# Attention and expert FFN on eight cores: out product behind the scores, 22 warm-up products, w1's parts first on GpSimd, centring on VectorE

## The chip, the cores and the metric

The kernel runs on one Trainium2 chip, on all 8 of its cores, each with one eighth of the batch. The cores do not talk to each other. The metric is the device time of the slowest core, in microseconds (us). Each core has five engines with a queue of their own each: TensorE (PE), VectorE (DVE), ScalarE (ACT), GpSimd (POOL) and SyncE (SP), which here only issues DMAs. Every queue runs strictly in the order in which the code is written; engines meet at semaphores.

## The reference

Each core has one batch element x of 1024 tokens by 128 features. With LN for a layer norm, `attention` and `experts` stand for:

```python
# attention, on h = LN(x), 4 heads of 32, keys in 8 chunks of 128
scores = clip(q @ k.T / sqrt(32), -10, 10)
scores = where(adj == 0, -10, scores)
attn = softmax(scores, within each chunk of 128 keys)
ctx = sum over chunks of attn @ v
out = ctx @ Wo.T + bo + h
x = x + (out - mean) * rsqrt(var + eps) * gamma + beta
# experts, on t = LN(x): 8 experts of width 256, the best 2 weighted by a softmax
h = relu(t @ W1[e] + b1[e]);  y = h @ W2[e] + b2[e]
x = x + sum over e of combine[t, e] * y
```

## The kernel before

The queries of a core are two halves of 512 (`NQ`), the keys eight chunks of 128 (`TB`), so the attention runs over 16 steps g = 0 to 15: 0 to 7 for the first half of the queries, 8 to 15 for the second. Step g needs, one engine after the other:

- PE `scores` (L458), two heads at a time (pair 0 and 1) into the PSUM tile `scores`. Pair p of step g waits for `clip` of step g-1, pair p, which frees the bank.
- DVE `clip` (L854), one instruction per pair, against a bound made from `adj` (`make_bound`, L847, one instruction for two steps).
- ACT `exp` (L676), one per pair, to `probs`.
- PE `sums` (L477, to `pden`) and `context` (L486, to `pctx`), written two steps behind the scores. ACT `ln_sums` and `one_over_sums` turn the sums into `rden`.
- DVE `normalise` (L867), three steps behind, to `part_ctx` (two buffers), and POOL `add_context` (L324), which adds it to `ctxs`. `normalise` of a step waits for an older `add_context` to give its buffer back.

The loops `for i in range(G + ...)` on PE (L548), ACT (L737), DVE (L1008) and POOL (L392) hold these calls and, at certain i, single pieces of other work. Because a queue is in order, the place of such a piece decides what stands behind it when it waits. The pieces are:

- Ahead of the loops PE runs `WARM_UP` products of the identity (L529) until the first normed tokens come (`turn_x`, L430), then q and k of the first 512 tokens (`project`, L437), and turns the heads into `stack_q` and `stack_k` by 16 products (`turn_heads`, L447). Each q and k is kept as an upper part (ACT, `upper_part`, L662) and a lower part (DVE, `lower_part`, L827).
- k, v and q of the other 512 tokens are made within the first steps: k at i = 0, v at i = 1 and 2 (`project_v`, `copy_v`), q at i = 4. SP writes these k and q to DRAM and reads them back as stacks (`stack_end`, L251). Scores wait for them at step 4 (k) and step 8 (q).
- Behind `stack_end` of q, SP's queue has the loads of w2 in four pieces into `w_raw` (L269 to L273), each behind the POOL instructions that read w1 from the same place. POOL splits w1 (pieces 0 to 3) and w2 (4 to 7) into an upper and a lower part (`weight_parts`, L341; one tensor_scalar at L337, one tensor_tensor at L339). A w2 piece waits for its load.
- The first half of the queries goes on while the second is under way: PE `out_project(0)` (L497) needs the seventh and last `add_context` of the first half; DVE `residual(0)` and `stats2(0)` at i = 12; POOL `rstd_of` and `shift_of`; ACT `norm` (L696), four instructions; POOL `scale_and_add` (times gamma, plus x); DVE `stats3(0)` at i = 15; ACT `rstd_of`; DVE `norm3(0)` behind the loop; PE `turn_x2(0)`, ACT `copy_x2(0)`, PE `gates(0)`. Then come the experts of the first half (`up`, L569) while DVE picks the best two.

The second half of the queries is centred by DVE already before the change (`centre`, L897, and `norm2`, L905, among the experts of the first half).

## Time and profile before

| what | us |
|---|---|
| median of 3 runs (lowest 163.18, highest 164.22) | 163.4 |
| the profiled execution | 164.58 |
| its span on the slowest core (core 3), first to last instruction | 162.8 |
| the spans of the other seven cores | 158.3 to 162.0 |
| PE busy in that span | 130.3 (80%) |
| DVE busy | 123.5 (76%) |
| ACT busy | 103.9 (64%) |
| POOL busy | 81.1 (50%) |

The rows further down are all of this profiled execution, and of core 3 where they name no other. In a row of the timeline stand the start, the time that the row covers (both us), the engine (a q behind its name is its queue, where DMAs are issued; PEld is the weight load), the line of the code, the operation, what is written and read, and the count; in brackets is how long the engine had been idle just before, and what released it. No engine is busy all the time, so what matters in each stage is which wait ends last.

### The profile page before, as it was taken

Reading aid. Unit: us, or ns where it says so; the run is one execution under the profiler, and the core shown is the slowest. Engines: PE = TensorE matmul, PEld = TensorE weight load, DVE = VectorE, ACT = ScalarE, POOL = GpSimd, SP = SyncE. Lnnn points to the kernel's source line nnn. Section 1 sums busy time; section 2 is a strip of 40 time slices with the busy share of each in tenths; the row PEclk is TensorE's granted clock in tenths of the full one; section 3 lists DMA queues with packets and bytes.
Section 4 is the critical chain, followed back from the end, with each engine's and each line's share of the span. In section 5 each row is a group of like instructions: output and inputs, shape, how many; then the busy total and the mean of one; then the engine's idle time right before and its main releaser. Section 6 shows DMA issues by size and latency. Waiting matters only on the chain.

```text
span 162.8 us, 2084 instructions; the slowest of 8 cores (158.3 to 162.8 us)
## 1 busy us (share of the span) xinstructions
PE 130.3 (80%) x646; PEld 76.5 (47%) x646; DVE 123.5 (76%) x216; ACT 103.9 (64%) x169; POOL 81.1 (50%) x79
## 2 busy tenths in 40 slices
PE   5479876599779999197957796992796699999992
PEld 5346644033223332062321275781684567787860
DVE  0567859677699899329967775999799936999991
ACT  3125566848478998705799745847586477867841
POOL 7101907800390899920984450664396263335580
PEclk9956999969999999959999999999599789999998
DMA  4799986700389300000000000291000039300001
GB/s 111 136 311 356 306 310 193 199 7 0 129 194 177 150 0 0 0 2 0 4 0 0 0 0 4 32 311 50 2 0 0 0 25 297 135 2 0 0 2 64
DMA packets 6555, 14.29 MB, mean 88 GB/s; under 512 B 752, under 2 KB 1408, under 8 KB 6416
## 3 DMA queue, kind: packets, MB, share of 16 engines
q1 hardware_dynamic: 6256, 13.68, 28.6%
q10 hardware_dynamic: 288, 0.48, 1.6%
q8 instruction: 5, 0.08, 0.3%
q14 instruction: 6, 0.05, 0.1%
HBM read 12.55 MB, written 1.61 MB: 87 GB/s over the span
## 4 chain that ended last, share of the span: by engine, by line
PE 34%; DVE 24%; issue 12%; POOL 10%; ACT 9%; DMA 9%; SPq 0%; ACTq 0%; DVEq 0%; POOLq 0%
PE scores L583 8%; PE pden L616 5%; POOL ctxs L332 5%; DMA w_raw<-in_w 5%; DVE clipped L863 4%; ACT probs L681 3%; PE pden L619 3%; DMA xall<-in_x 3%; DVE weighted L1051 3%; PE scores L473 2%; POOL w_lo L339 2%; PE pden L483 2%; DVE xall L912 2%; PE pctx L493 2%; DVE x L921 2%
## 5 line engine op out<-in xcount | busy, mean ns | idle before, releaser
L681 ACT ACTIVATE probs<-clipped 128x1024 f32<-128x1024 f32 x32 | 33.7, 1054 | 19.1 <-DVE clipped L863 18.8
L863 DVE SCALAR_TENSOR_TENSOR clipped<-scores,adj 128x1024 f32<-128x1024 f32 x32 | 37.7, 1213 | 8.5 <-PE scores L473 8.1
L418 POOL TENSOR_TENSOR hid_lo<-weighted,hid_hi 128x512 fp32r<-128x512 f32 x21 | 29.7, 1426 | 27.2 <-ACT hid_hi L776 27.2
L332 POOL TENSOR_TENSOR ctxs<-ctxs,part_ctx 128x512 f32<-128x512 f32 x14 | 19.2, 1369 | 24.5 <-DVE part_ctx L878 24.4
L473 PE MATMUL scores<-stack_q,stack_k 128*128 128x512 f32 x64 | 23.4, 468 | 5.6 <-DVE clipped L863 5.1
L768 ACT ACTIVATE relu<-scores,consts 128x512 f32<-128x512 f32 x32 | 20.2, 684 | 5.3 <-PE scores L583 5.3
L473 PEld LDWEIGHTS scores<-stack_q,stack_k 128*128 128x128 f32 x64 | 11.2, 205 | 21.2 <-DVE clipped L863 17.6
L483 PE MATMUL pden<-probs,ones 128*32 128x512 f32 x128 | 17.8, 630 | 2.9 <-ACT lnden L688 2.9
L493 PE MATMUL pctx<-probs,v 128*32 128x512 f32 x128 | 16.8, 594 | 2.6 <-ACT v L673 2.0
L776 ACT ACTIVATE hid_hi<-weighted 128x512 fp32r<-128x512 f32 x32 | 18.4, 632 | 0.5 <-DVE weighted L1051 0.4
L1051 DVE TENSOR_TENSOR weighted<-relu,spread 128x512 f32<-128x512 f32 x24 | 16.3, 726 | 0.2 <-ACT relu L768 0.2
L1059 DVE TENSOR_TENSOR hid_lo<-weighted,hid_hi 128x512 fp32r<-128x512 f32 x11 | 13.9, 1273 | 2.4 <-ACT hid_hi L776 2.2
L583 PE MATMUL scores<-x_hi,w_hi 128*128 128x512 f32 x32 | 13.6, 424 | 0.0
L583 PE MATMUL scores<-x_lo,w_hi 128*128 128x512 f32 x32 | 13.1, 411 | 0.0
L583 PE MATMUL scores<-x_hi,w_lo 128*128 128x512 f32 x32 | 13.1, 410 | 0.0
L878 DVE TENSOR_TENSOR part_ctx<-pctx,rden 128x512 f32<-128x512 f32 x14 | 9.5, 684 | 2.4 <-issue 1.4
L616 PE MATMUL pden<-hid_hi,w_hi 128*128 128x512 f32 x32 | 11.3, 438 | 0.0
L339 POOL TENSOR_TENSOR w_lo<-w_raw,w_hi 128x512 fp32r<-128x512 f32 x8 | 10.6, 1327 | 0.7
L619 PE MATMUL pden<-hid_lo,w_hi 128*128 128x512 f32 x32 | 10.8, 408 | 0.1
L616 PE MATMUL pden<-hid_hi,w_lo 128*128 128x512 f32 x32 | 10.5, 410 | 0.0
L493 PEld LDWEIGHTS pctx<-probs,v 128*32 128x32 f32 x128 | 4.1, 112 | 13.3 <-issue 7.7
L337 POOL TENSOR_SCALAR w_hi<-w_raw 128x512 fp32r<-128x512 f32 x8 | 5.4, 676 | 9.4 <-DMA w_raw<-in_w 9.4
(143 smaller groups left out, 202.6 us busy)
## 6 DMA issues: line engine op xcount, KB each, us to landing
adj<-in_adj SPq DMA_DIRECT2D x8, 512.0 KB, 12.0
spread<-comb_rows_dram SPq DMA_DIRECT2D x12, 256.0 KB, 6.4
w_raw<-in_w SPq DMA_DIRECT2D x1, 1024.0 KB, 15.5
stack_k<-qk_parts SPq DMA_DIRECT2D x4, 256.0 KB, 4.5
stack_q<-qk_parts SPq DMA_DIRECT2D x4, 256.0 KB, 4.7
w_raw<-in_w SPq DMA_DIRECT2D x4, 256.0 KB, 7.6
xall<-in_x SPq DMA_DIRECT2D x2, 256.0 KB, 5.7
out_dram<-lnden SPq DMA_DIRECT2D x4, 128.0 KB, 1.8
```

Source lines behind the costliest of these rows:

```text
L332: pool.tensor_tensor(ctxs[qc][:, :], ctxs[qc][:, :], part_ctx[g % 2][:, :], ALU.add).then_inc(s_add, 1)
L418: pool.tensor_tensor(hid[n % HIDS][1][:, k, :], act_m[n % HIDS][:, k, :], hid[n % HIDS][0][:, k, :].bitcast(F32), ALU.subtract).then_inc(( ...
L473: q = pe.matmul(sc[pair][:, i, :], stack[1][:, h, P * k:P * (k + 1)], stack[0][:, h, QC * qc:QC * (qc + 1)], start=True, stop=True)
L483: q = pe.matmul(pden[DH * h:DH * (h + 1), :], ones[:, :], probs[g % 3][:, h, :], start=True, stop=True)
L493: q = pe.matmul(pctx[g % 2][DH * h:DH * (h + 1), :], v[:, k, DH * h:DH * (h + 1)], probs[g % 3][:, h, :], start=True, stop=True)
L583: q = pe.matmul(sc[n % 2][:, k, :], w[:, e, cols], x[:, :], start=(at == 0), stop=(at == 2))
L616: pe.matmul(pden[:, :], w[:, e, P * k:P * (k + 1)], hi[:, k, :], start=False, stop=False)
L681: act.activation(probs[g % 3][:, heads, :], clipped[g % 2][:, heads, :], ACT.Exp, scale=CLIP / HALF)\
L768: act.activation(act_r[n % 2][:, k, :], sc[n % 2][:, k, :], ACT.Relu, bias=b1[:, e * HC + k:e * HC + k + 1]).then_inc(s_relu, 1)
L776: act.activation(hid[n % HIDS][0][:, k, :], act_m[n % HIDS][:, k, :], ACT.Copy).then_inc(s_hh, 1)
L863: dve.scalar_tensor_tensor(out=clipped[g % 2][:, heads, :], in0=sc[pair][:, :, :], scalar=-HALF, in1=bound[:, qc, k, :].unsqueeze(1).to_br ...
L1051: dve.tensor_tensor(act_m[n % HIDS][:, k, :], act_r[n % 2][:, k, :], weight, ALU.mult)\
```

## The change

- `WARM_UP` goes from 10 to 22 products.
- ACT makes the upper part of k (second tokens) between the two `exp` of step 0, and no longer behind them; DVE makes the lower part between the two `clip` of step 1, where it stood behind those of step 0. The lower part of q goes in the same way from behind step 4 into step 5.
- Both `project_v` stand in step 1 of PE; ACT copies v's first part ahead of the second `exp` of step 1 and its second part right behind it, where that stood in step 2 behind `ln_sums(0)`.
- POOL splits all four pieces of w1 before its loop, ahead of every `add_context`. The pieces of w2 stand behind the `add_context` of i = 5 to 8 (numbers 2 to 5) where they stood ahead of those of i = 6 to 9 (numbers 3 to 6), so that the order of the two kinds among each other stays the same there. The parts of b2 and `pick_rows` are both at i = 9, ahead of the last `add_context` of the first half.
- PE's `out_project(0)` stands behind the scores of step 12 and ahead of `sums(10)`; before, it stood ahead of the scores of step 12. DVE's `residual(0)` and `stats2(0)` stand behind both `clip` of step 12 (before: between them).
- ACT's `norm` and POOL's `shift_of` are gone. DVE runs `centre(0)` (four instructions: minus the mean, times gamma) behind `stats2(0)`, and POOL's `scale_and_add` multiplies by `rstd2` where it multiplied by gamma.
- DVE's `stats3(0)` is one step sooner (behind both `clip` of step 14). ACT's `rstd_of` for it is ahead of `ln_sums(13)`, where it stood behind `one_over_sums(13)`. PE's `turn_x2(0)` and ACT's `copy_x2(0)` are ahead of `sums(14)` and `ln_sums(14)`; before, `turn_x2(0)` stood behind `context(14)`.
- `up` of the first expert of each half waits for the upper part of x2 at its start and for the lower part only at its third product.

```diff
-WARM_UP = 10
+WARM_UP = 22
...
             def scale_and_add():
...
                 pool.wait_ge(s_ctr, 1)
-                pool.tensor_tensor(block, block, row(R_GAMMA).unsqueeze(1).to_broadcast([P, TC, D]), ALU.mult)\
-                    .then_inc(s_gm, 1)
-                pool.wait_ge(s_gm, 1)
+                pool.wait_ge(s_r2, 1)
+                pool.tensor_tensor(block, block, rstd2[:, :].unsqueeze(2).to_broadcast([P, TC, D]), ALU.mult)\
+                    .then_inc(s_scaled, 1)
...
-                if 2 <= i < 2 + W_PIECES:
-                    weight_parts(i - 2)
-                if 6 <= i < 6 + W_PIECES:
-                    weight_parts(W_PIECES + i - 6)
...
+            for n in range(W_PIECES):
+                weight_parts(n)
+            for i in range(LAG_NORM + 1, G + LAG_NORM):
+                if i == 13:
+                    rstd_of(mv2[:, :, :], rstd2[:, :], s_mv2, 1, s_eps2, s_r2)
+                    scale_and_add()
+                add_context(i - LAG_NORM)
+                if 5 <= i < 5 + W_PIECES:
+                    weight_parts(W_PIECES + i - 5)
+                if i == 9:
...
+                if i == 9:
+                    pick_rows()
...
-                if i == 2:
                     project_v(1, pctx[0])
...
+                if i == 12:
+                    out_project(0)
+                if i == 16:
+                    turn_x2(0)
                 if i >= LAG_PV:
                     sums(i - LAG_PV)
                     context(i - LAG_PV)
-                if i == 11:
-                    out_project(0)
-                if i == 16:
-                    turn_x2(0)
...
                 if i < G:
                     exp(i, 0)
+                if i == 0:
+                    upper_part(1, 1, misc, 3)
+                if i == 15:
+                    rstd_of(mv3[:, :, :], rstd3[:, :], s_mv3, 1, s_eps3, s_r3)
+                if i == 1:
+                    copy_v(0, pctx[1], 4)
                 if i >= LAG_LN:
                     ln_sums(i - LAG_LN)
-                if i == 2:
-                    copy_v(1, pctx[0], 5)
-                if i == 13:
-                    norm(res, res, rstd2, shift2, s_sh2, s_ctr)
                 if i < G:
                     exp(i, 1)
-                if i == 0:
-                    upper_part(1, 1, misc, 3)
                 if i == 1:
-                    copy_v(0, pctx[1], 4)
+                    copy_v(1, pctx[0], 5)
...
                 clip(i, 0)
+                if i == 1:
+                    lower_part(1, 1, misc, 3)
+                if i == 5:
+                    lower_part(0, 1, misc, 4)
+                clip(i, 1)
                 if i == 12:
                     residual(0)
                     stats2(0)
-                if i == 15:
+                    centre(0)
+                if i == 14:
                     stats3(0)
-                clip(i, 1)
-                if i == 0:
-                    lower_part(1, 1, misc, 3)
-                if i == 4:
-                    lower_part(0, 1, misc, 4)
```

PE, around the out product of the first half (`ctxs0`), before: it stands between the products of step 9 and the scores of step 12.

```order
65 L483 MATMUL pden<-probs0,ones 32x512 x4
66 L493 MATMUL pctx1<-probs0,v 32x512 x4
67 L505 MATMUL misc<-consts,ctxs0 128x128 x4
68 L473 MATMUL scores0<-stack_q,stack_k 128x512 x2
69 L473 MATMUL scores1<-stack_q,stack_k 128x512 x2
```

PE at the same place of the changed kernel (`L493` is now the out product, `L461` the scores, `L471` and `L481` sums and context):

```order
66 L481 MATMUL pctx1<-probs0,v 32x512 x4
67 L461 MATMUL scores0<-stack_q,stack_k 128x512 x2
68 L461 MATMUL scores1<-stack_q,stack_k 128x512 x2
69 L493 MATMUL misc<-consts,ctxs0 128x128 x4
70 L471 MATMUL pden<-probs1,ones 32x512 x4
71 L481 MATMUL pctx0<-probs1,v 32x512 x4
```

The scores of step 12 went ahead of the out product; the sums and the context of step 10 stayed behind it.

POOL, from the last piece of w2 to x plus the normed rows, before:

```order
41 L332 TENSOR_TENSOR ctxs0<-ctxs0,part_ctx0 128x512
42 L353 TENSOR_TENSOR pick<-ident 16x1024
43 L332 TENSOR_TENSOR ctxs0<-ctxs0,part_ctx1 128x512
44 L337 TENSOR_SCALAR b2_hi<-b2_raw 16x128
45 L339 TENSOR_TENSOR b2_lo<-b2_raw,b2_hi 16x128
46 L332 TENSOR_TENSOR ctxs1<-ctxs1,part_ctx1 128x512
47 L303 TENSOR_SCALAR mv2<-mv2 128x4
48 L305 TENSOR_TENSOR rstd2<-mv2,neghalf 128x4
49 L309 TENSOR_SCALAR shift2<-mv2 128x4
50 L312 TENSOR_TENSOR shift2<-shift2,rstd2 128x4
51 L332 TENSOR_TENSOR ctxs1<-ctxs1,part_ctx0 128x512
52 L318 TENSOR_TENSOR res<-res,rows 128x512
```

POOL at the same place of the changed kernel:

```order
41 L324 TENSOR_TENSOR ctxs0<-ctxs0,part_ctx0 128x512
42 L329 TENSOR_SCALAR b2_hi<-b2_raw 16x128
43 L331 TENSOR_TENSOR b2_lo<-b2_raw,b2_hi 16x128
44 L345 TENSOR_TENSOR pick<-ident 16x1024
45 L324 TENSOR_TENSOR ctxs0<-ctxs0,part_ctx1 128x512
46 L324 TENSOR_TENSOR ctxs1<-ctxs1,part_ctx1 128x512
47 L301 TENSOR_SCALAR mv2<-mv2 128x4
48 L303 TENSOR_TENSOR rstd2<-mv2,neghalf 128x4
49 L310 TENSOR_TENSOR res<-res,rstd2 128x512
50 L314 TENSOR_TENSOR xall<-xall,res 128x512
51 L324 TENSOR_TENSOR ctxs1<-ctxs1,part_ctx0 128x512
```

The parts of b2 are now ahead of the last addition to `ctxs0`, and the scaling and the sum with x are ahead of the second addition to `ctxs1`, with no shift between.

DVE, in the first two steps, before: the lower part of k stands behind two `clip`.

```order
24 L863 SCALAR_TENSOR_TENSOR clipped<-scores,adj 128x1024 x2
25 L831 SCALAR_TENSOR_TENSOR k_lo<-misc,consts,k_hi 128x512
26 L863 SCALAR_TENSOR_TENSOR clipped<-scores,adj 128x1024 x2
27 L851 TENSOR_SCALAR adj<-adj 128x1024
```

DVE in the changed kernel (`L842` is `clip`, `L810` the lower part):

```order
24 L842 SCALAR_TENSOR_TENSOR clipped<-scores,adj 128x1024 x3
25 L810 SCALAR_TENSOR_TENSOR k_lo<-misc,consts,k_hi 128x512
26 L842 SCALAR_TENSOR_TENSOR clipped<-scores,adj 128x1024
27 L830 TENSOR_SCALAR adj<-adj 128x1024
```

One `clip` went ahead of it.

## Rows read from the trace of the kernel before

**Rows 1.** The page's first line: the span of the slowest core.
```profile
span 162.8 us, 2084 instructions; the slowest of 8 cores (158.3 to 162.8 us)
```

**Rows 2.** Timeline of PE, the warm-up products: start, us, instruction, [idle before].
```profile
1.65 4.05 PE L531 MATMUL misc<-ident 128*128 128x128 f32 x20 [1.65 <-POOL ident L360]
```

**Rows 3.** PE by stretches: from:to, us, busy (instructions), granted clock, DMA share, GB/s.
```profile
8.30:9.50 1.20, 1.12 (x4) 0.52 0.98 313
...
14.50:15.00 0.50, 0.50 (x5) 0.50 1.06 434
```

**Rows 4.** Timeline of DVE before the heads are turned.
```profile
13.41 0.69 DVE L851 TENSOR_SCALAR adj<-adj 128x1024 f32<-128x1024 int32 x1 [0.57 <-DMA adj<-in_adj]
14.02 0.74 DVE L831 SCALAR_TENSOR_TENSOR q_lo<-pctx,consts,q_hi 128x512 fp32r<-128x512 f32 x1
```

**Rows 5.** DVE by stretches (columns as in rows 3): first clip to q's second lower part.
```profile
19.63:42.10 22.47, 15.63 (x17) 0.92 0.43 139
```

**Rows 6.** Timeline, DVE and ACT, steps 0 to 4.
```profile
23.68 0.75 DVE L831 SCALAR_TENSOR_TENSOR k_lo<-misc,consts,k_hi 128x512 fp32r<-128x512 f32 x1 [1.70 <-ACT k_hi L664]
...
26.61 1.47 DVE L851 TENSOR_SCALAR adj<-adj 128x1024 f32<-128x1024 int32 x1
...
30.69 0.59 ACT L673 ACTIVATE v<-pctx 128x512 f32<-128x512 f32 x1
...
33.68 1.23 DVE L863 SCALAR_TENSOR_TENSOR clipped<-scores,adj 128x1024 f32<-128x1024 f32 x1 [2.63 <-PE scores L473]
...
42.10 0.75 DVE L831 SCALAR_TENSOR_TENSOR q_lo<-misc,consts,q_hi 128x512 fp32r<-128x512 f32 x1 [2.05 <-ACT q_hi L664]
```

**Rows 7.** Timeline: issue of w2's loads, and POOL at the first piece.
```profile
45.95 1.86 SPq L272 DMA_DIRECT2D w_raw<-in_w  x4
...
53.36 0.62 POOL L337 TENSOR_SCALAR w_hi<-w_raw 128x512 fp32r<-128x512 f32 x1 [4.54 <-DMA w_raw<-in_w]
```

**Rows 8.** The same POOL row on core 1 and on core 2.
```profile
53.15 0.62 POOL L337 TENSOR_SCALAR w_hi<-w_raw 128x512 fp32r<-128x512 f32 x1 [6.04 <-DMA w_raw<-in_w]
...
50.68 0.62 POOL L337 TENSOR_SCALAR w_hi<-w_raw 128x512 fp32r<-128x512 f32 x1 [3.16 <-DMA w_raw<-in_w]
```

**Rows 9.** POOL by stretches.
```profile
53.36:69.30 15.94, 15.61 (x15) 1.00 0.07 27
...
69.28:70.10 0.82, 0.74 (x3) 0.81 0.00 0
77.11:79.86 2.75, 2.58 (x3) 1.00 0.00 0
...
82.19:84.82 2.63, 2.55 (x3) 1.00 0.00 0
```

**Rows 10.** Timeline: DVE at step 12, and at norm3.
```profile
72.18 1.22 DVE L863 SCALAR_TENSOR_TENSOR clipped<-scores,adj 128x1024 f32<-128x1024 f32 x1 [5.45 <-PE scores L473]
...
89.86 0.35 DVE L921 TENSOR_SCALAR x<-xall,mv,rstd 128x128 f32<-128x128 f32 x1 [1.48 <-ACT rstd L656]
```

**Rows 11.** DVE by stretches: from residual(0) to step 13; step 13; step 14; stats3(0).
```profile
73.32:76.95 3.63, 3.56 (x13) 1.00 0.00 0
76.95:79.87 2.92, 2.92 (x4) 1.00 0.00 0
79.87:84.27 4.40, 2.96 (x4) 1.00 0.02 4
...
85.40:86.60 1.20, 1.17 (x10) 1.00 0.00 0
```

**Rows 12.** PE by stretches: the last sums and context; the out product.
```profile
91.62:93.47 1.85, 1.85 (x17) 1.00 0.00 0
...
69.45:70.78 1.33, 1.33 (x8) 0.63 0.00 0
```

**Rows 13.** Timeline of DVE: centre(1), and norm2(1) beside POOL.
```profile
104.66 1.49 DVE L901 SCALAR_TENSOR_TENSOR res<-res,mv,rows 128x128 f32<-128x128 f32 x4
...
106.19 3.09 DVE L912 SCALAR_TENSOR_TENSOR xall<-res,rstd,xall 128x128 f32<-128x128 f32 x4
```

More of the change, by code:

```diff
@@ L118, in build @@
         rstd2, rstd3 = (sb(f"rstd{n}", [P, TC]) for n in (2, 3))
-        shift2 = sb("shift2", [P, TC])
         x2 = sb("x2", [P, TC, D])
@@ L305, in rstd_of @@
                 pool.tensor_tensor(rstd, mv[:, :, 1], neghalf[:, :], ALU.pow).then_inc(done, 1)
-            def shift_of(mv, rstd, shift, ready, done):
-                pool.tensor_scalar(shift, mv[:, :, 0], -1.0, 0.0, ALU.mult, ALU.add).then_inc(done, 1)
-                pool.wait_ge(done, 1)
-                pool.wait_ge(ready, 1)
-                pool.tensor_tensor(shift, shift, rstd, ALU.mult).then_inc(done, 1)
             def scale_and_add():
@@ L571, in up @@
                 if e == 0:
-                    pe.wait_ge(s_x2l, c + 1)
+                    pe.wait_ge(s_x2h, c + 1)
                     if c == 0:
@@ L582, in up @@
                     for w, x, at in ((w_hi, hi, 0), (w_lo, hi, 1), (w_hi, lo, 2)):
+                        if e == 0 and k == 0 and at == 2:
+                            pe.wait_ge(s_x2l, c + 1)
                         q = pe.matmul(sc[n % 2][:, k, :], w[:, e, cols], x[:, :], start=(at == 0), stop=(at == 2))
@@ L694, in one_over_sums @@
                 act.activation(rden[g % 2][:, :], lnden[g % 2][:, :], ACT.Exp, scale=-1.0).then_inc(s_R, 1)
-            def norm(to, of, rstd, shift, ready, done):
-                act.wait_ge(ready, 2)
-                for n in range(TC):
-                    q = act.activation(to[:, n, :], of[:, n, :], ACT.Identity, scale=rstd[:, n:n + 1],
-                                       bias=shift[:, n:n + 1])
-                q.then_inc(done, 1)
             def copy_x2(c):
@@ L737, in _ @@
             for i in range(G + LAG_INV):
-                if i == 17:
+                if i == 16:
                     copy_x2(0)
@@ L757, in _ @@
                     one_over_sums(i - LAG_INV)
-                if i == 15:
-                    rstd_of(mv3[:, :, :], rstd3[:, :], s_mv3, 1, s_eps3, s_r3)
             exp_difference(0)
```

21 lines of the change are left out of this document (4 added, 17 removed).

## Prediction

> **What bounds the kernel now.** I read the cores first, then the chain of work that ended last, then the timeline of core 3 stage by stage with the waits beside it. Core 3 is the slowest, with a span of 162.8 us [rows 1]. The other cores show the same waits at the same places, so one core stands for all. No engine bounds the whole. In a plain step of the attention DVE works without a gap and needs 2.92 us [rows 11], and the stages differ in what breaks that rhythm:
>
> - First clip to q's second lower part, 19.63 to 42.10: DVE is busy for 15.63 of 22.47 us [rows 5]. Of the 6.84 us idle, 6.38 stand at three places: 1.70 for k's upper part, 2.63 for scores that stood behind a context product waiting for v's second part (ACT reached it at 30.69), and 2.05 for q's upper part [rows 6].
> - 53.36 to 69.30: POOL. It stood idle for 4.54 us until w2's first piece had landed [rows 7] and then ran 15 instructions back to back, 15.61 of 15.94 us [rows 9]: four pieces, five additions, `pick_rows`. The last addition released the out product. DVE stood for 5.45 us meanwhile, as the scores of step 12 were queued behind that product [rows 10].
> - Step 14 took 4.40 us and not 2.92 [rows 11]: ACT's `exp` stood behind `norm`, which waited for POOL's shift. Then DVE waited 1.48 us for ACT's rstd ahead of `norm3` [rows 10].
>
> From `norm3(0)` on a fixed chain follows (transpose, copy, gates at 93.47, choice, experts), which the change hardly touches.
>
> **The change, part by part.** Times are of core 3; primed ones are of the changed kernel.
>
> *Warm-up.* Ten products (20 records) filled 1.65 to 5.70 [rows 2]. The transposes at 8.30 to 9.50 still had a granted clock of 0.52, the first turning products at 14.50 to 15.00 one of 0.50, the level of 1.2 GHz [rows 3]. Twelve more products are 24 records: at most 4.9 us at the same 0.20 each, at least half of that if the clock rises meanwhile, so they end between 8.2 and 10.6. That may hold up the first transposes by 0 to 2 us. But DVE can't begin q's lower part before `make_bound` is done at 14.10, and that waits for a DMA of adj [rows 4]. So all that PE gains before is cover for the delay, and only the turning of the heads comes sooner. I take 0.5 us (q's lower part was ready at 14.76, PE still at the slow clock); bounds 0 and 1. First clip' = 19.1.
>
> *k, v and q of the second tokens.* All three stalls have something to do in front of them now: a clip stands ahead of each lower part, and v is copied a step sooner. Ahead of q's lower part DVE then has its 15.63 us of work, and a clip, a `normalise` and a `make_bound` more (1.2, 0.7, 0.7). With no idle time it would begin at 19.1 + 15.63 + 2.6 = 37.3, 4.8 sooner than 42.10. I leave 0.4 for small waits (one `make_bound` took 1.47 us beside POOL, one 0.69 alone [rows 4, 6]): 4.4 sooner. Bounds: 2.4 (2.4 us of the idle time stay) and 4.8.
>
> *w1's parts first.* They are done long before w2 comes. The loads of w2 are issued by SP behind q's stack. They follow q's lower part: it began at 42.10, the piece was usable at 53.36, 11.26 later [rows 6, 7]. So it lands at 53.36 - 4.4 = 49.0. The wait for it was 3.16 to 6.04 us on other cores [rows 8], so the landing is good to 1.5 us either way. That w1's last piece goes ahead of the first addition takes away a wait of SP's for it; I give that nothing.
>
> *Additions and out product.* From the landing POOL has the same 15.94 us, and 0.82 for b2's parts [rows 9], now in front: last addition' ends at 49.0 + 16.8 = 65.8. DVE is held by POOL's additions as before, through `part_ctx`. The two clips of step 12 are not behind the out product any more: they lie in its wait. Out product: 1.33 us at a clock of 0.63 [rows 12], 1.1 with what idle time leaves of the clock; `residual(0)`' begins at 66.9. Before, it began at 73.32 [rows 11]: 6.4 sooner, of which 4.4 come from q, 2.0 from the order.
>
> *Centring.* From `residual(0)` to step 13 took 3.63 us [rows 11]. Less one clip (1.2), plus `centre(0)`. Its price is the same four instructions of the other half, 1.49 us; the nearest others, `norm2(1)` beside POOL's work, took 3.09 [rows 13]. I take 1.5, as POOL has nothing to do then but wait for DVE; the bound is 3.1. Step 13' begins at 66.9 + 3.9 = 70.8, against 76.95: 6.1 sooner. The Trainium skill speaks against this move (SBUF — State Buffer, Who interferes with whom): a VectorE instruction with two SBUF inputs shuts out a GpSimd instruction that reads SBUF, or waits for it to its end. `centre` has two such inputs. By that page the 1.5 becomes 3.1 only if an addition runs beside it, and the sum would be 1.6 more. The 3.09 against 1.49 agrees with it.
>
> *x plus the normed rows.* POOL's addition, `rstd_of` took 2.75 us, the multiplication and the sum 2.63 [rows 9]: 5.4 behind the `normalise` that ends at 70.8, so x1' at 76.2. `stats3(0)` stands behind both clips of step 14, at 70.8 + 2.92 + 2.3 = 76.0. It fits by a hair: wait 0.2.
>
> *Steps 13 to norm3.* Before, 76.95 to 89.86, 12.91 us. Now three plain steps and `stats3` (1.20 [rows 11]) and 0.2: 10.2. ACT has no `norm`, and its rstd has a whole step. `norm3(0)`' at 81.0, 8.9 sooner.
>
> *Transpose first.* Now four groups of sums and contexts stand behind the transpose and ahead of the gates, before there were two, in 1.85 us [rows 12]. So 1.85 is given back: gates' at 93.47 - 8.9 + 1.9 = 86.5, 7.0 sooner. `up`'s later wait for the lower part gives nothing, as PE comes to it only behind the gates.
>
> Sum: 4.4 (w2 sooner) + 2.0 (order at step 12) - 0.3 (centring) + 2.8 (steps 14, 15) - 1.9 (transpose first) = 7.0. The experts take what they took. The span goes from 162.8 to 155.8; its execution of 164.58 lies 1.2 above the median of 163.4. With the difference taken off the median: **156.4 us**.
>
> **The rivals.**
>
> *A. w2 doesn't come sooner* (0.19). The waits in steps 0 to 4 only move (scores of step 4 wait for k's stack, `make_bound` for POOL), or the load takes its time with all cores reading at once. For it: POOL's wait differed by 2.9 us between cores with the same code. Against it: 6.38 of 6.84 idle us have named causes, all in the edit. With half of the 4.4 gone: 158.6; with all: 160.8. I count 158 to 161.8 here.
>
> *B. POOL is no longer the bound* (0.13). If w2's piece landed 5 us sooner still, DVE would run its 2.92 us steps from about 47.4 (step 8') to 59.1 (step 12'), and `residual(0)` would begin at 61.4, 5.5 before my 66.9: 150.9. Against it: 5 of 11.26 us of writing, reading back and loading would have to go. Part of it gives 152 to 154.6.
>
> *C. The clock falls again* (0.06). PE is up sooner but has a gap between the projections and q's lower part at 14.1. Before, it had fallen (or not risen) by 8.30, behind a gap from 5.70 on [rows 2, 3]. From q's lower part at 14.76 to the first clip at 19.63 [rows 4, 5] PE mostly turns heads; at half the clock those 4.9 us take up to 4 more. I take half: 158.4. The Trainium skill has the gate the same way (TensorE: Matmul & The Clock Gate, Part 1): throttled by default, released by activity, and the ramp is worth less than 1% of a span. Of mine the warm-up is 0.3%.
>
> *D. Slower* (0.02). The loads of w2 come so late that POOL's chain ends behind where it did. Each us of landing is one of time. From 49.0, the gain is gone at 56.0, and it is slower by 1% at 57.6, 19 us behind q's lower part. Nothing in rows 7 and 8 is near that.
>
> **How the numbers follow.** The forecast, 154.6 to 158, has 0.59, and 0.01 stays for no effect at all. The range has to hold 8 in 10: I take 153.2 to 159.8. The upper end has A with three quarters of the gain by q gone, the lower one a part of B with the idle time of steps 0 to 4 all gone. About 1% is what a measurement can tell from no change, so the bounds are 161.8 and 165.0. Faster: the forecast, B, nearly all of A and C, 0.95; within 1%: 0.03; slower: 0.02.
>
> **What would show it.** DVE begins q's second lower part at 37 to 38.5. POOL's first w2 piece starts near 49, and its 17 instructions run without a gap to about 66. The out product starts right behind, and ahead of it both clips of step 12 are done. `centre` takes 1.5 us; step 14 takes 2.9 plus 1.2; `norm3(0)` has no wait; gates near 86.5. I am wrong if the landing doesn't follow q's lower part, if `stats3(0)` waits by more than 1 us, which would hold up step 15 and cost its whole length, or if gates and experts take more than their 69.3 us (162.8 less 93.5 [rows 1, 12]).

## The result, and the profile after

| | changed kernel | kernel before, measured beside it |
|---|---|---|
| median | 165.37 us (4 runs, 164.94 to 165.86) | 163.81 us (4 runs, 163.18 to 164.43) |
| ratio | 1.0142, 95% interval 1.0083 to 1.0201 | |
| timed again (e5, 12 runs) | 164.95 us, ratio 1.0095 (1.0056 to 1.0133) | 163.15 us |

The forecast was 156.4 us, with a range of 153.2 to 159.8. The kernel became slower by about 1%, which had been given 0.02. The profiled execution (165.86 us) has this span:

```profile
span 164.1 us, 2130 instructions; the slowest of 8 cores (158.5 to 164.1 us)
```

All rows of the changed kernel that follow are of its slowest core, core 6, where no other is named. Below, a "mean start" is the mean over the eight cores of where one row of the timeline starts. It is the better measure for comparing kernels, since cores of one execution differ by some us. Shifts are taken before rounding. In some executions the cores of one die take longer at a lower clock: the ratios leave these out, the medians do not, and for e6 and e17, whose profiles are of such executions, the mean starts are of cores 4 to 7 alone.

| mean start, us | before | after | shift | forecast shift |
|---|---|---|---|---|
| first clip | 18.8 | 18.3 | -0.5 | -0.5 |
| q's second lower part | 40.7 | 41.4 | +0.7 | -4.4 |
| first piece of w2 on POOL | 51.8 | 52.4 | +0.6 | -4.4 |
| `residual(0)` | 71.7 | 71.3 | -0.5 | -6.4 |
| `norm3(0)` | 88.3 | 85.3 | -3.0 | -8.9 |
| gates(0) | 91.9 | 93.7 | +1.8 | -7.0 |
| span | 160.3 | 161.7 | +1.4 | -7.0 |

The table already names two places: up to q's lower part, where 5 us are missing, and from `norm3(0)` to the gates, where 4.8 are lost and not 1.9. In between, w2's first piece to `residual(0)` takes 18.9 and not 19.9, a gain of 1.0 where 2.0 was forecast, and `residual(0)` to `norm3(0)` takes 14.0 and not 16.5, as forecast.

**Steps 0 to 4.** SP's queue, then PE, then DVE; these answer to [rows 6]:

```profile
21.44 0.34 SPq L253 DMA_DIRECT2D qk_parts<-k_hi  x1
22.73 0.33 SPq L253 DMA_DIRECT2D qk_parts<-k_lo  x1
27.89 2.02 SPq L258 DMA_DIRECT2D stack_k<-qk_parts  x4
...
45.80 3.64 SPq L270 DMA_DIRECT2D w_raw<-in_w  x4
```
```profile
34.44 2.04 PE L461 MATMUL scores<-stack_q,stack_k 128*128 128x512 f32 x4 [4.93 <-DMA stack_k<-qk_parts]
```
```profile
21.96 0.74 DVE L810 SCALAR_TENSOR_TENSOR k_lo<-misc,consts,k_hi 128x512 fp32r<-128x512 f32 x1
...
35.77 2.36 DVE L842 SCALAR_TENSOR_TENSOR clipped<-scores,adj 128x1024 f32<-128x1024 f32 x2 [4.03 <-PE scores L461]
...
40.45 1.22 DVE L842 SCALAR_TENSOR_TENSOR clipped<-scores,adj 128x1024 f32<-128x1024 f32 x1 [1.13 <-ACT probs L670]
41.59 0.74 DVE L810 SCALAR_TENSOR_TENSOR q_lo<-misc,consts,q_hi 128x512 fp32r<-128x512 f32 x1
```

The three stalls did go: k's lower part starts without a wait, 1.7 us sooner than on core 3 of the kernel before (1.1 in the means). But the write of its upper part is issued at 21.44 and the read-back only at 27.89, just behind w1, which POOL could use at 27.25, and the scores of step 4 wait 4.93 us for k's stack. DVE then stands for 4.03 us at one place, and PE's clock falls:

```profile
core 6: us, PE busy (x), PEclk, DMA share, GB/s
29.50:34.40 4.90, 0.00 (x1) 0.95 0.78 192
...
33.90:37.30 3.40, 2.86 (x6) 0.50 0.00 0
37.30:41.60 4.30, 4.30 (x30) 1.00 0.00 0
85.40:89.15 3.75, 0.00 (x0) 0.92 0.00 0
...
88.50:95.30 6.80, 6.15 (x28) 0.50 0.00 0
```

So w2's first piece is as late as it was [rows 7]:

```profile
54.42 0.62 POOL L329 TENSOR_SCALAR w_hi<-w_raw 128x512 fp32r<-128x512 f32 x1 [8.62 <-DMA w_raw<-in_w]
```

**Step 12 to the gates.** DVE, against [rows 10, 11, 13], then PE against [rows 12]:

```profile
73.20 0.69 DVE L862 TENSOR_TENSOR res<-misc,xn 128x512 f32<-128x512 f32 x1 [3.18 <-PE misc L493]
...
75.25 1.14 DVE L880 SCALAR_TENSOR_TENSOR res<-res,mv,rows 128x128 f32<-128x128 f32 x4
...
82.40 0.87 DVE L869 BATCH_NORM_STATS2 st<-xall 128x6 f32<-128x128 f32 x4 [0.29 <-POOL xall L314]
...
87.04 2.06 DVE L900 TENSOR_SCALAR x<-xall,mv,rstd 128x128 f32<-128x128 f32 x4
```
```profile
71.28 1.88 PE L493 MATMUL misc<-consts,ctxs 128*128 128x128 f32 x8 [3.34 <-POOL ctxs L324]
...
89.15 1.11 PE L500 MATMUL misc<-ident,x 128*128 128x128 f32 x4 [3.77 <-DVE x L900]
90.20 1.94 PE L471 MATMUL pden<-probs,ones 128*32 128x512 f32 x8
91.91 1.93 PE L481 MATMUL pctx<-probs,v 128*32 128x512 f32 x8
93.61 1.91 PE L471 MATMUL pden<-probs,ones 128*32 128x512 f32 x8
95.32 1.06 PE L481 MATMUL pctx<-probs,v 128*32 128x512 f32 x8
96.31 1.06 PE L507 MATMUL misc<-consts,x2s 128*128 128x8 f32 x8
```

The transpose waits 3.77 us in PE's queue for `norm3`, ahead of four groups of sums and contexts. At the end of that wait the clock falls to 0.5, the level of 1.2 GHz, until 95.3, so the next three groups, of 1.06 us each at the full clock, take 1.9 each.

### The profile page after: what moved, and what is told of

It reads as the page before. It is cut to its first block, busy times and chain, and to the rows that moved or that the text cites. A ratio compares the mean times of both kernels' runs of the same rounds, so it can differ in the third digit from the quotient of the medians.

```text
span 164.1 us, 2130 instructions; the slowest of 8 cores (158.5 to 164.1 us)
## 1 busy us (share of the span) xinstructions
PE 133.5 (81%) x670; PEld 78.9 (48%) x670; DVE 125.6 (77%) x220; ACT 102.2 (62%) x165; POOL 80.4 (49%) x77
## 4 chain that ended last, share of the span: by engine, by line
PE 30%; DVE 21%; DMA 20%; POOL 13%; issue 7%; ACT 4%; SPq 2%; ACTq 0%; DVEq 0%; POOLq 0%
PE scores L572 7%; DMA adj<-in_adj 7%; PE pden L605 5%; DMA w_raw<-in_w 5%; POOL ctxs L324 5%; DMA qk_parts<-k_hi 4%; PE pden L608 3%; POOL w_lo L331 3%; DMA stack_k<-qk_parts 3%; PE pden L471 3%; DVE weighted L1031 3%; DVE x L900 2%; DVE st L869 2%; DVE xall L891 2%; DMA qk_parts<-q_lo 2%
## 5 line engine op out<-in xcount | busy, mean ns | idle before, releaser
L842 DVE SCALAR_TENSOR_TENSOR clipped<-scores,adj 128x1024 f32<-128x1024 f32 x32 | 37.7, 1217 | 7.2 <-PE scores L461 6.0
L461 PE MATMUL scores<-stack_q,stack_k 128*128 128x512 f32 x64 | 22.1, 451 | 9.0 <-DMA stack_k<-qk_parts 4.9
L461 PEld LDWEIGHTS scores<-stack_q,stack_k 128*128 128x128 f32 x64 | 10.7, 196 | 24.8 <-issue 12.0
L471 PE MATMUL pden<-probs,ones 128*32 128x512 f32 x128 | 19.6, 689 | 0.0
L481 PE MATMUL pctx<-probs,v 128*32 128x512 f32 x128 | 17.7, 626 | 1.5 <-DVE part_ctx L857 1.5
L677 ACT ACTIVATE lnden<-pden 128x512 f32<-128x512 f32 x16 | 9.4, 584 | 8.8 <-PE pden L471 8.8
L481 PEld LDWEIGHTS pctx<-probs,v 128*32 128x32 f32 x128 | 4.2, 120 | 14.0 <-issue 9.3
```

The lines of the kernel that those rows point to most:

```text
L461: q = pe.matmul(sc[pair][:, i, :], stack[1][:, h, P * k:P * (k + 1)], stack[0][:, h, QC * qc:QC * (qc + 1)], start=True, stop=True)
L471: q = pe.matmul(pden[DH * h:DH * (h + 1), :], ones[:, :], probs[g % 3][:, h, :], start=True, stop=True)
L481: q = pe.matmul(pctx[g % 2][DH * h:DH * (h + 1), :], v[:, k, DH * h:DH * (h + 1)], probs[g % 3][:, h, :], start=True, stop=True)
L842: dve.scalar_tensor_tensor(out=clipped[g % 2][:, heads, :], in0=sc[pair][:, :, :], scalar=-HALF, in1=bound[:, qc, k, :].unsqueeze(1).to_br ...
```

## The experiments

Ratios are to the kernel before, measured beside each run, with the 95% interval; 1% is 1.64 us. They test two theories. Theory 1: k's stack stands behind w1 and adj in SP's queue, and w2 behind q. Theory 2: the transpose costs PE's idle time and its clock. The rivals stand in the expectations.

**The transpose back (e1)**

```diff
-                if i == 16:
-                    turn_x2(0)
                 if i >= LAG_PV:
                     sums(i - LAG_PV)
                     context(i - LAG_PV)
+                if i == 16:
+                    turn_x2(0)
...
-                if i == 16:
+                if i == 17:
                     copy_x2(0)
```

> The changed kernel with one thing undone: the transpose of x2 (PE) stands behind context(14) again, and its copy on ACT one step later. Theory (the transpose ahead of sums(14) holds up four groups of sums and contexts while it waits for norm3, PE stands still, and its clock falls): norm3(0) stays where it is, norm3 to gates takes 3.6 to 4.5 us as before the change, where the changed kernel took 9.3, and the time is 160.5 to 162.5. Rival 1 (my forecast of 1.85 us was right, and the other 3.9 come from something else, such as DVE or ACT being late): 163 to 164. Rival 2 (the loss only moves into the gates): as the changed kernel, 165 to 166.

Measured: 163.5 us, ratio 0.999 (0.994 to 1.004), 1.0 to 1.5% below the two ratios of the changed kernel. The same edit was made on two other kernels further down: 0.9774 to 0.9654 (e3, e11) and 1.0013 to 0.9879 (e10, e16). So it is worth 1.7 to 2.5 us each time, where 3 to 5 was expected: theory 2 held in kind, at half its price, and the time lies in the range of rival 1. On e16, core 1, PE has sums and context in front of the transpose, and no fall of the clock (so on four of the eight cores):

```profile
84.89 1.06 PE L471 MATMUL pden<-probs,ones 128*32 128x512 f32 x8 [2.16 <-ACT lnden L678]
85.74 1.07 PE L481 MATMUL pctx<-probs,v 128*32 128x512 f32 x8
86.74 0.66 PE L500 MATMUL misc<-ident,x 128*128 128x128 f32 x4
87.33 1.07 PE L471 MATMUL pden<-probs,ones 128*32 128x512 f32 x8
88.21 1.04 PE L481 MATMUL pctx<-probs,v 128*32 128x512 f32 x8
89.18 1.06 PE L507 MATMUL misc<-consts,x2s 128*128 128x8 f32 x8
```

From `norm3` to the gates the means are 3.6 us before, 8.4 after, 5.8 (e11) and 5.6 (e16). The remaining 2.0 to 2.2 are neither the transpose nor the length of `norm3`: here the transpose starts without a wait of its own, 0.27 us behind the end of `norm3`. It stands behind `sums(14)`, which waited 2.16 us for `ln_sums(13)` and began 0.50 us after `norm3` did. ACT, same core; the first row is one of the two `exp` of step 15, the next two are `rstd_of`, which the change put ahead of `ln_sums(13)`:

```profile
82.77 1.06 ACT L671 ACTIVATE probs<-clipped 128x1024 f32<-128x1024 f32 x1 [1.02 <-DVE clipped L843]
83.74 0.28 ACT L644 ACTIVATE mv<-mv,eps 128x4 f32<-128x4 f32 x1
84.05 0.21 ACT L646 ACTIVATE rstd<-mv 128x4 f32<-128x4 f32 x1
84.16 0.58 ACT L678 ACTIVATE lnden<-pden 128x512 f32<-128x512 f32 x1
```

Before, on core 3, `sums(14)` began 1.82 us ahead of `norm3` (89.86):

```profile
88.04 1.07 PE L483 MATMUL pden<-probs,ones 128*32 128x512 f32 x8 [0.97 <-ACT lnden L688]
```

With the transpose back, `norm3` to gates takes 4.8 us on each core whose clock holds (six in e1, three in e11, four in e16), against 3.6 before, and 6.2 to 6.5 on the others, where the clock falls behind the 2.16 us. No run put `ln_sums(13)` back in front, so this cause is read from the rows and not shown by an experiment.

**w1's load behind k's stack (e2)**

```diff
-            sp.dma_start(w_raw[:, :, :], t["w1"]).then_inc(s_w1, 16)
             sp.dma_start(b2_raw[:, :], t["b2"]).then_inc(s_b2, 16)
             stack_end(1, 3, s_stk)
+            sp.dma_start(w_raw[:, :, :], t["w1"]).then_inc(s_w1, 16)
```

> The changed kernel with the load of w1 behind the four reads of k's stack in SP's queue. Theory (k's upper part was ready 2.2 us sooner, but its write to DRAM took 6.4 us, as it stood behind the 1 MB of w1 in the same queue): the write takes 2 to 3 us, k's stack is there near 29 to 30 where it came at 34.3, scores of step 4 have a wait of under 1 us, and DVE begins q's second lower part at 37 to 39. Rival (the stack is late because of adj's tail or its own four reads, not of w1): the write still takes 5 us and more, scores of step 4 at 33 or later. The total is open: w1's parts then begin near 35 instead of 27 and keep POOL from its additions, which may hold up normalise by as much as was gained; 162 to 168.

Measured: 163.31 us, 0.9984 (0.9939 to 1.0028). Of theory 1 the first half held: the reads of k's stack were issued at a mean of 24.2 instead of 27.0. The second failed: the scores of step 4 began at 32.4 (33.8), and q's lower part at 39.6 (41.4). Now the reads had w1 behind them, and took 8.2 us from the first issue to the scores instead of 6.8. Even so q's lower part is 1.8 us sooner, and the time 1.1 to 1.6% below the two ratios of the changed kernel, about what that is worth.

**w2's loads ahead of q (e3)**

```diff
-            stack_end(0, 4, s_stq)
             for i in range(W_PIECES):
...
+            stack_end(0, 4, s_stq)
```

> The changed kernel with the four loads of w2 ahead of the writes of q's parts in SP's queue, so that they follow w1's parts on POOL (done near 35.5) and not q's lower part (41.6). Theory (POOL's chain of pieces and additions from w2's landing sets the end of the first half): w2's first piece lands near 42 to 45, POOL has no wait of over 1 us there, the last addition to ctxs0 ends 3 to 5 us sooner than 71.2, and the time is 161 to 163. Rival 1 (q's stack is held up by the loads of w2 and the scores of step 8 wait instead): scores of step 8 wait by over 4 us (2.6 in the changed kernel), and the time stays at 164 to 167. Rival 2 (DVE, not POOL, is the bound by then): the wait goes, the end of the additions moves by under 1.5 us, 164 to 165.4.

Measured: 160.06 us, 0.9774 (0.970 to 0.985), below the 161 to 163 of theory. POOL, on core 4:

```profile
47.48 1.67 POOL L324 TENSOR_TENSOR ctxs<-ctxs,part_ctx 128x512 f32<-128x512 f32 x1 [5.17 <-DVE part_ctx L857]
49.12 0.62 POOL L329 TENSOR_SCALAR w_hi<-w_raw 128x512 fp32r<-128x512 f32 x1
```

No wait for w2 on any core, `residual(0)` at 65.8 (71.3), `norm3(0)` at 79.6 (85.3). And q's lower part was no sooner: 42.1 (41.4). So `residual(0)` comes 5.5 us sooner without q, by the place of the loads, where I had hoped for 4.4 through q. The scores of step 8 wait 0.6 us in the mean, so rival 1 did not come.

**10 warm-up products (e4), and the changed kernel again (e5)**

```diff
-WARM_UP = 22
+WARM_UP = 10
```

> The changed kernel with 10 warm-up products, as before the change. My forecast gave the twelve more products 0.5 us (bounds 0 and 1): 165.9, and the first clip at 19.1 to 19.7 instead of 18.5. Rival (the longer warm-up gains more, since PE's clock is up for the projections and the turning of the heads): first clip at 20 or later, 166.5 or more. Rival 2 (the gain of the first clip is lost at step 4, where k's stack is waited for): first clip later by 0.5 to 1, time the same within 0.3.

> The changed kernel itself, timed again beside the three others of this call, since with 10 warm-up products the time was 163.4 (12 runs) and in the result with 22 it was 165.4 (4 runs). Theory (the longer warm-up costs 1 to 2.5 us of the whole, because with it PE's wait for k's stack at step 4 is longer and the clock falls there): 164.8 to 166. Rival (the two calls differ by what the measurement scatters): 163 to 164.

Measured: e4 163.36 us, 0.9976 (0.9939 to 1.0012); e5 164.95 us, 1.0095 (1.0056 to 1.0133). The first clip was 0.6 us later with 10 (18.9 in the mean), but no time expected of e4 held: 22 products are 1.2% slower here. Steps 4 and 5 on core 0, 34 products of PE each, the changed kernel and e4:

```profile
core 0: us, PE busy (x), PEclk, DMA share, GB/s
32.84:40.21 7.37, 7.37 (x34) 0.77 0.00 0
```
```profile
core 0: us, PE busy (x), PEclk, DMA share, GB/s
31.37:37.17 5.80, 5.80 (x34) 1.00 0.00 0
```

The same products take 1.57 us more at a clock of 0.77. In the changed kernel the clock falls behind the wait for k's stack on all eight cores (six of eight in e5), in e4 on three. The mean wait is 4.5 us in the one and 2.6 in the other. In the kernel before it fell once between 25 and 32 on six cores, so a fall as such is not new.

**adj's end behind k's stack (e6), and three edits together (e7, e8, e18)**

```diff
-            for i in range(ADJ_LOADS):
+            for i in range(ADJ_EARLY):   # 5
                 load_adj(i)
...
             stack_end(1, 3, s_stk)
+            for i in range(ADJ_EARLY, ADJ_LOADS):
+                load_adj(i)
```

> The changed kernel with the last three of the eight loads of adj (1.5 MB, needed from step 10 on) behind the reads of k's stack in SP's queue, not ahead of w1. Theory (k's stack stands in the queue behind all of adj and w1, and this queue is what sets steps 0 to 4): w1 is there near 19 to 21 instead of 25.9 (mean of the cores), k's upper part is written in 2 to 3 us instead of 5.9, scores of step 4 start at 29 to 31 with a wait of under 1.5 us instead of 33.8 with 4.5, q's lower part begins at 37 to 38.5 as I had forecast, and the time falls by 2.5 to 4.5 us against the changed kernel. Rival 1 (the four reads are slow by themselves): scores of step 4 at 32.5 or later, q's lower part at 40 or later, time within 1 us. Rival 2 (DVE then waits for a late part of adj): make_bound of step 3 or 4 waits over 1 us and takes back half.

> The changed kernel with three edits: the last three loads of adj behind k's stack, w2's loads ahead of the writes of q's parts, the transpose back behind context(14). Theory (the three causes lie one behind the other, so their gains add, 3 + 5.3 + 2.5 less what DVE's own 2.92 us a step does not let through): norm3(0) at 76 to 78, time 150 to 154. Rival (two of them share one wait): 155 to 158.

> The same three edits with 10 warm-up products. If the wait of step 4 is gone, theory says that the longer warm-up no longer costs anything and gives the 0.5 us forecast: this one is 0.3 to 0.7 us above the same with 22. Rival (the warm-up costs by itself, through the loads it runs beside): this one is 1 us or more below it.

> The kernel of e7 again (last three loads of adj behind k's stack, w2 ahead of q's parts, transpose back), with more rounds: it has been the fastest so far. 156.5 to 158, ratio 0.955 to 0.967.

Measured: e6 163.57 us, 0.9953 (0.990 to 1.0006); e7 157.05 us, 0.9595 (0.953 to 0.966); e8 158.18 us, 0.9673 (0.961 to 0.974); e18 158.27 us, 0.9643 (0.959 to 0.970). In e6 (cores 4 to 7) w1's parts began at 20.8 and the reads were issued at 24.9, 2 us sooner than in the changed kernel, but the scores of step 4 began at 32.7 and q's lower part at 39.6: for the places rival 1 was nearer than theory 1. Its time was not: 1.4% (2.3 us) below e5, where theory had 2.5 to 4.5 and rival 1 at most 1. The three edits together missed the 150 to 154 of theory and gave what their rival said, with `norm3(0)` at 78.2. With them 22 products are no longer slower than 10, though the intervals of e7 and e8 overlap.

**The warm-up in the kernel before (e9), the moves of k, v and q undone (e10, e13)**

e9 has only `WARM_UP = 22` in the kernel before; e10 undoes these moves in the changed one:

```diff
+                if i == 2:
                     project_v(1, pctx[0])
...
-                if i == 1:
+                clip(i, 1)
+                if i == 0:
                     lower_part(1, 1, misc, 3)
-                if i == 5:
+                if i == 4:
                     lower_part(0, 1, misc, 4)
-                clip(i, 1)
```

with ACT's `upper_part` and `copy_v` back in the same way; e13 has 10 products as well.

> The kernel before with 22 warm-up products and nothing else. Forecast of step warm-up: 0.5 us faster (ratio 0.997). Theory from the run with 10 products in the changed kernel (22 cost 1.6 us there): the first clip is 0.5 us sooner here too, but the wait for k's stack or for v at step 4 takes it, and the time is 0 to 1.5 us longer, ratio 1.000 to 1.009. Rival (the cost there belongs to the new wait at step 4): faster by 0.3 to 0.8 us.

> The changed kernel with only the moves of k, v and q undone (PE, ACT and DVE in steps 0 to 5 as before the change; w1's parts first, 22 warm-up products and the rest stay). My forecast gave these moves 4.4 us: 169. Theory now (their stalls moved to k's stack, and q's lower part begins when it did): within 1 us of the changed kernel, q's lower part at 40.5 to 42. Rival (the moves harm, since DVE and PE stop in one long wait at step 4 in which the clock falls, not in three short ones): q's lower part 1 us or more sooner than in the changed kernel, time 1 us or more below it.

> The changed kernel with the moves of k, v and q undone and 10 warm-up products. Theory (the two act on each other: with the moves PE stands in one wait of 4.4 us for k's stack at step 4 and its clock falls there, without them the waits are short and the warm-up only gives its 0.5 to 0.9): this one is 0.5 to 0.9 us above the same with 22 products (e10, ratio 1.001), ratio 1.004 to 1.007. Rival (22 products cost something in the changed kernel whatever the moves): this one is 1 us or more below, ratio 0.990 to 0.995.

| ratio to before | 10 products | 22 products |
|---|---|---|
| kernel before | 1 | e9 0.9948 (0.9905 to 0.9991) |
| changed, moves undone | e13 1.0023 (0.9986 to 1.0061) | e10 1.0013 (0.9976 to 1.0050) |
| changed | e4 0.9976 (0.9939 to 1.0012) | e5 1.0095 (1.0056 to 1.0133) |

The longer warm-up costs only with the moves (1.2%, 1.9 us), the moves only with the longer warm-up (0.8%, 1.3 us). The rivals of e9 and e10 held: with the other part away, each is good or cannot be told from nothing. e13 fell between theory and rival, within the interval of e10. q's lower part was at 40.1 in e10, against 41.4 and 41.0 in the two profiles with the moves.

**Both harmful parts undone (e16), w2 and transpose (e11)**

> The changed kernel with two parts undone: the moves of k, v and q, and the transpose ahead of sums(14). What is left is the order at step 12 (2.0 in the forecast), centring and steps 14 and 15 (2.5), 22 warm-up products (0.5 forecast, 0.9 measured in the kernel before) and w1's parts first (0). Theory (these terms hold, less 1 us that norm3 takes longer beside POOL's addition, and less 0.6 as the out product waits for a POOL chain that is 0.8 longer): 159.5 to 161. Rival (something else in the change costs, so that the order at step 12 or the centring gives nothing at the end): 162 to 163.5.

> The changed kernel with w2's loads ahead of the writes of q's parts and the transpose back behind context(14), adj's loads as they were. Theory (the gains of the two add, 4.5 and 2 to 3): 157.5 to 159, ratio 0.965 to 0.975, and adj's part in the best version so far was 1 to 1.5 us. Rival (adj's part was nothing): 156.8 to 157.4.

e16 is e10 with e1's edit, e11 is e3 with e1's edit. Measured: e16 162.08 us, 0.9879 (0.984 to 0.992); e11 158.3 us, 0.9654 (0.959 to 0.972), as theory had it. In e16 `norm3(0)` starts at 83.4, 4.9 us sooner than before; the terms of the forecast without q were 0.5 + 2.0 + 2.5 = 5.0. That they agree is in part luck: w2's piece is 1.0 sooner and not 0.5, from there to `residual(0)` 1.3 are gained and not 2.0, and only the 2.5 behind it is as forecast. Of these 4.9 the gates keep 2.9 and the mean span 2.8, as `norm3` to gates takes 2.0 longer than before; the time expected (159.5 to 161) allowed 1 us for that. The ratio puts e16 at 161.8 us, between that range and the rival's. e7 is 0.6% below e11, less than the intervals tell apart, so what adj's place gave is not settled.

**The loads held back (e12), half of w2 (e17)**

```diff
-            for i in range(ADJ_LOADS):
+            for i in range(ADJ_EARLY):   # 6
                 load_adj(i)
...
             stack_end(1, 3, s_stk)
+            sp.wait_ge(s_stk, 64)
+            for i in range(ADJ_EARLY, ADJ_LOADS):
+                load_adj(i)
```

This on top of e11; e17 has two of w2's four loads ahead of q's parts and two behind the reads of q's stack.

> The same two edits, and the last two loads of adj behind k's stack in SP's queue and held back until the stack has landed, so that neither they nor w2 run beside its reads. Theory (the reads took 7.6 us from the issue to the scores with 2.5 MB of loads behind them in the queue, and 6.8 with nothing behind them but 1 MB and more ahead; alone they take 4 to 5): scores of step 4 at 29.5 to 31, wait under 1.5 us, no fall of PE's clock there, q's lower part at 35.5 to 37.5. As POOL is not waiting for w2 any more, of this 1 to 2 us reach the end: 155 to 156.5. Rival (the reads are slow by themselves, also alone, as 8 cores read rows back at once): scores of step 4 at 32 or later, time as with the three edits, 156.8 to 157.6.

> The kernel of e12 (two loads of adj held back until k's stack has landed) with only half of w2 ahead of the writes of q's parts and the other half behind the reads of q's stack. In e12 q's lower part began at 37.2 (mean of the cores), as forecast, but scores of step 8 then waited 4.4 us for q's stack, which stood behind adj and all of w2. Theory (that queue is what took the gain back): the wait at step 8 falls to 1.5 to 3, residual(0) starts at 62.5 to 64.5 instead of 66.9, time 155.5 to 157. Rival (w2's second half comes late instead, and POOL waits for it by 2 us and more): 157.5 to 159.5.

Measured: e12 159.62 us, 0.9687 (0.961 to 0.976). It shows what held up the chain of k: against e11 only two loads of adj moved, and w2's were held back with them, and q's lower part went from a mean of 40.9 to 37.2. Core 4, PE and DVE:

```profile
30.79 1.17 PE L465 MATMUL scores<-stack_q,stack_k 128*128 128x512 f32 x4 [1.08 <-DMA stack_k<-qk_parts]
...
49.29 2.04 PE L465 MATMUL scores<-stack_q,stack_k 128*128 128x512 f32 x4 [4.73 <-DMA stack_q<-qk_parts]
```
```profile
36.58 0.74 DVE L814 SCALAR_TENSOR_TENSOR q_lo<-misc,consts,q_hi 128x512 fp32r<-128x512 f32 x1
```

With w1 and less of adj ahead of k's writes and nothing beside its reads, the wait of step 4 is 0.5 to 2.3 us, the reads take 6.8 us from their issue to the scores (not the 4 to 5 of theory), and q's lower part is where the forecast had it (37.7). But then w2 and adj ran ahead of q's stack:

```profile
31.54 2.08 SPq L273 DMA_DIRECT2D w_raw<-in_w  x4
36.03 0.33 SPq L254 DMA_DIRECT2D qk_parts<-q_hi  x1
37.35 0.33 SPq L254 DMA_DIRECT2D qk_parts<-q_lo  x1
42.17 1.74 SPq L259 DMA_DIRECT2D stack_q<-qk_parts  x4
```

From the last write to the first read 4.8 us pass, and the scores of step 8 wait 4.4 us in the mean, so the expected 155 to 156.5 were missed. In e17, core 4, that wait is:

```profile
48.33 1.16 PE L470 MATMUL scores<-stack_q,stack_k 128*128 128x512 f32 x4 [2.86 <-DMA stack_q<-qk_parts]
```

On cores 4 to 7 the wait falls from 4.3 to 1.7 us and `residual(0)` from 66.1 to 61.9; POOL waits for w2 on one core of eight, by 1.0. The time is 157.58 us, 0.9571 (0.951 to 0.963); the ratio puts it at 156.5, within the 155.5 to 157 of theory, and the rival's mechanism is not there.

**POOL's chain thinned out (e14, e15)**

```diff
+            pool.wait_ge(s_b2, 16)
+            into_parts(b2_raw[:, :], [part[:, :] for part in b2], W_PIECES)
             for i in range(LAG_NORM + 1, G + LAG_NORM):
...
-                if 5 <= i < 5 + W_PIECES:
-                    weight_parts(W_PIECES + i - 5)
-                if i == 9:
+                if 4 <= i < 4 + W_PIECES:
+                    weight_parts(W_PIECES + i - 4)
+                if i == 8:
                     pick_rows()
```

> The kernel with three edits (e7, 157.05) and three more on POOL: b2's parts right behind w1's, w2's pieces at i = 4 to 7 instead of 5 to 8, and the rows of pick behind the addition of i = 8 instead of ahead of the last. Theory (with w2 there in time, POOL is still busy without a gap from its second addition at 44.2 to its last at 63.1, and DVE waits for it; 4.5 us of that work now lie in gaps of POOL): residual(0) starts at 61.5 to 63 instead of 64.3 (mean of the cores), time 154.5 to 156. Rival (DVE's own steps of 2.92 us and the scores of step 8, which wait for q's stack, are the bound by then): 156.5 to 157.5.

> The kernel of e14 with w2's last piece behind q's stack in SP's queue instead of ahead of it. Theory of the queue (q's stack stands behind w2 as k's stood behind w1: scores of step 8 waited 4.4 us in e12 and up to 4.3 in e7): the wait at step 8 falls by 0.5 to 1.5 us, time 0.3 to 1 us below e14. Rival (three pieces hold it up as four do, and the last piece lands late for POOL): equal to e14 or up to 1 us above.

Measured: e14 158.2 us (4 runs), e15 157.55 us, 0.9621 (0.956 to 0.968); `residual(0)` at 65.2 and 64.4, no sooner than in e7. Taking 4.5 us out of POOL's chain gave nothing, and e14's time lies above both ranges expected; so with w2 there in time POOL no longer seems to set the end, and what does is not shown. The best kernels (e7, e15, e17, e18) lie between 157.0 and 158.3 us, and the runs don't rank them.

## Why the prediction was wrong

- **Warm-up** (-0.5, counted within the next term). Right by itself: first clip 0.5 sooner, and 0.85 us (0.9948) in the kernel before. Forecast rival C looked for the clock's fall ahead of 14.1. It fell 20 us later, at a wait that the change made longer.
- **k, v and q** (-4.4). The term that failed. I took DVE's 15.63 us of work as all there is between the first clip and q, and allowed 0.4 for small waits. But the path that was next, two writes to DRAM, four reads and PE's wait for all of them, was in the trace of before, hidden by the stalls. k's stack landed there only 2.0 us (mean; 0.1 to 3.7) before the scores of step 4 began. One core did not stand for all, as I had taken it: on core 3, which I read, the room was 2.9 us, and on core 4 PE already waited:

```profile
34.48 1.16 PE L473 MATMUL scores<-stack_q,stack_k 128*128 128x512 f32 x4 [0.80 <-DMA stack_k<-qk_parts]
```

  With k's upper part issued 1.6 us sooner (21.2 against 22.8) its read-back was issued 1.1 us later (27.0 against 25.9) and the stack landed 0.5 later, as the write stood behind w1's 1 MB. The Trainium skill (DMA: Bandwidth & Descriptors, Queues, rings and completion order) has each ring of SP's queue consumed in order, and e2 agrees: with w1 moved behind, the reads were issued 2.8 us sooner. With the loads out of the way (e12) q's lower part began where the forecast had it. That was rival A, its first mechanism; A as a whole had been given 0.19, with a worst case of nothing gained. With 22 warm-up products the moves even cost 0.8%; that steps 4 and 5 then run at the low clock is seen in the profiles, that this is the whole of it is only argued.
- **w2 11.26 us behind q** (the landing). It held: 11.0 in the means (52.4 less 41.4), 12.8 on core 6. That it had to follow q at all was the cheaper thing to ask about: e3 moved one line and gained more than the term had promised.
- **Order at step 12** (-2.0). Mis-sized: from w2's first piece to `residual(0)` the means are 19.9 us before and 18.9 after, 1.0 gained. The 0.82 us of b2 stood in front of the last addition as said. But from the out product to `residual(0)` it takes 2.0 us (before 3.8) and not the 1.1 of the forecast: on core 6 the product took 1.88 us, PE standing idle for 3.34 before it.
- **Centring** (+0.3), **steps 13 to norm3** (-2.8). Right. `centre` took 1.14 us (1.5 taken, 3.1 the bound), `stats3` waited 0.29 (0.2), `norm3` not at all. But the gates don't get all of it: 1.48 of the gain was DVE's wait for ACT, during which PE did `sums(14)` and `context(14)`. These now start after `norm3` does, wherever the transpose stands; with the transpose back that costs 1.2 us (4.8 against 3.6).
- **Transpose first** (+1.9). Mis-sized: 4.8 in the means, 5.7 between the two slowest cores (9.27 against 3.61). I counted the two groups that moved and priced them at the full clock, 1.9. Left out were the longer `norm3` that the transpose waits for (0.9, see the last section) and the half clock of the transpose and the three groups behind it, to which PE fell in its wait of 3.77 us (2.9, the rest of the 5.7). Putting it back gives 1.7 to 2.5 us of the time.
- **Gates to the end** (unchanged). Right: 68.4 us before, 68.0 after.

Sum in the means: q gave +0.7 and not -4.4, the stretch from `norm3` to the gates +4.8 and not +1.9, the order at step 12 -1.0 and not -2.0. That is 5.0, 2.9 and 1.0 us; w2's landing and the stretch behind the gates give back 0.4, which leaves the 8.4 between the forecast shift of -7.0 and the +1.4 of the mean span. Rival D had the right sign by another mechanism.

**Open.** Why k's stack is there about 1 us sooner with 10 warm-up products than with 22 (scores of step 4 at 32.6 and 33.8; w1 landed sooner too, by 1.0) was not settled. Each is one profiled execution, so it may be scatter, though the difference in time is not; in e7 and e8 it is the other way round, 32.1 with 22 products and 32.8 with 10.

## What to carry to other kernels

Before pricing a stall that goes, follow each of its consumers to the next thing it needs, DMAs and their queue included, and ask when that arrives; what nobody waits for today may have 1 or 2 us to spare and no more. A piece of work that waits in an in-order queue is priced by all that stands behind it and by the clock that PE loses while it stands. And when a load is late because of its place in a queue, try the place first: it was worth more here than all the reordering on the engines.

## What the runs showed of the hardware

- **`norm3` took 2.06 us and not 1.12.** Before, it waited 1.48 us for ACT, and so started after POOL's addition was over:

```profile
88.46 1.28 POOL L332 TENSOR_TENSOR ctxs<-ctxs,part_ctx 128x512 f32<-128x512 f32 x1 [2.40 <-DVE part_ctx L878]
```
```profile
89.86 1.12 DVE L921 TENSOR_SCALAR x<-xall,mv,rstd 128x128 f32<-128x128 f32 x4 [1.48 <-ACT rstd L656]
```

  Without the wait it runs beside the next addition (87.20 to 88.50 on core 6), on all eight cores. 0.94 of the 1.48 us went back that way. Nearly all of it is in one of the four instructions, the second, which took 1.29 us where the others took 0.34 and ended at 88.6, just behind the addition; the first two together:

```profile
87.04 1.54 DVE L900 TENSOR_SCALAR x<-xall,mv,rstd 128x128 f32<-128x128 f32 x2
```

  The Trainium skill (SBUF — State Buffer, Who interferes with whom) has this for a tensor_scalar in a two-port mode, and the rows agree. I had weighed the same section for `centre`, where it cost nothing (1.14 us), and not for `norm3`. No run moved the addition away, so the cause is argued from these rows and not shown. It costs time only where the transpose waits for `norm3`, as in the changed kernel.
- **A warm-up can cost.** 22 products gained 0.5% in the kernel before and lost 1.2% in the changed one. The clock's later falls stand behind different waits in the two, which is the likely cause and not shown.
- **Reads that have loads behind them take longer.** From the first issue of k's four reads to the scores that wait for them: 6.8 to 7.0 us with nothing behind them (changed kernel, e1, e4, e5), 8.2 with w1 behind (e2), 7.6 with three loads of adj and w2 behind (e7), 6.8 and 7.0 with the loads held back (e12, e17). All are means of eight cores.
